# First-group rows tile by tile, w1 rounding shared by VectorE and GpSimd, conv loads ahead of the second group's rows

### What does this kernel compute?

```
x = x + xattn(ctx, layernorm(x))    # B=4, S=2048, D=512
#   memory = layernorm(x): rows are shifted (conv half by 19, short half by 77 rows), ctx goes
#   in at the end of the short half, a strided conv of the oldest rows (4 taps, 512x512) in the other
Wq = clip(round(W / (mean|W| + 1e-5)), -1, 1)        # for W1 (2048x512) and W2 (512x2048)
x = x + relu(layernorm(x) @ Wq1.T + b1) @ Wq2.T + b2
```

### Which lines change?

The first group's last three row slots come in three transfers, and VectorE waits for each tile alone. The split of the bias overflow (`split_over`) moves from between tile 0 and tile 1 into the layer-1 loop, behind chunk 8. ScalarE takes the second root after three w1 sums instead of four, and both sums of ScalarE and VectorE that stood between the parts of the tiles move: all four tiles are turned and split in a row. GpSimd makes signs for chunks 0 and 1 only and rounds chunks 4, 6, 8, 10 and 12 to 15; VectorE rounds chunks 2, 3, 5, 7, 9 and 11 itself. In the queue the four conv weight transfers stand ahead of the second group's rows, and each waits for the rounding of its own chunks on both engines. The warm-ups between the turns go; those between the threshold products are set anew.

```diff
 CHAIN_FIRST = 2
+CHAIN_REST = T + 1 - CHAIN_FIRST
...
-W1_SIGNS = 6
+W1_SIGNS = 2
+W1_POOL = (4, 6, 8, 10, 12, 13, 14, 15)
+OVER_AT = 8
 SIGN_SIZE = 0.5
 WARM_ROWS = 6
-WARM_TURN = 3
-W1_EARLY_SUMS = 4
-W1_TURN_SUMS = (None, 4, 5, None)
-W1_LAST_SUMS = (6, 7, 8)
-W1_LAST_WARM = (8, 1, 0)
+W1_EARLY_SUMS = 3
+W1_LAST_SUMS = (3, 4, 5, 7, 6, 8)
+W1_LAST_WARM = (2, 2, 6, 4, 2, 1)
 WARM_FIRST = 4
...
     chain_first = given("chain_first_rows", (P, C_ALL + CHAIN_FIRST * D))
-    chain_rest = given("chain_rest_rows", (P, (T + 1 - CHAIN_FIRST) * D))
+    chain_rest = given("chain_rest_rows", (CHAIN_REST, P, D))
     x = given("x_rows", (HALVES, P, TH * D))
...
             first = C_ALL + CHAIN_FIRST * D
             sp.dma_start(consts_chain[:, 0:first], chain_first).then_inc(chain_loaded[0], DMA)
-            sp.dma_start(consts_chain[:, first:], chain_rest).then_inc(chain_loaded[1], DMA)
+            for j in range(CHAIN_REST):
+                sp.dma_start(chain_rows[:, CHAIN_FIRST + j, :], chain_rest[j]).then_inc(chain_loaded[1 + j], DMA)
             for j, (f, n) in enumerate(zip(W1_FIRST, W1_PARTS)):
                 load_weights(w1_raw, w1, f, n, w1_loaded[j])
             sp.dma_start(conv_rows[:, :], windows).then_inc(windows_loaded, DMA)
...
             sp.wait_ge(zeros_made, 1)
             sp.dma_start(b2_sum[0:1, :], b2).then_inc(b2_loaded, DMA)
+            for k in range(CD):
+
+                if k == 0:
+                    sp.wait_ge(total_ready, 1)
+                    sp.wait_ge(w1_signs_made, W1_SIGNS)
+                by_pool = len([c for c in W1_POOL if c < (k + 1) * RATE])
+                sp.wait_ge(w1_dve_rounded, (k + 1) * RATE - W1_SIGNS - by_pool)
+                if by_pool > 0:
+                    sp.wait_ge(w1_pool_rounded, by_pool)
+                sp.dma_start(conv_wt[:, k * RATE:(k + 1) * RATE, :].rearrange("p r d -> p (r d)"), conv_w[k]).then_inc(
+                    conv_w_loaded[k], DMA)
             for j in range(HALVES):
                 load_memory(j)
             for j in range(HALVES):
                 load_x(j)
-            for k in range(CD):
-
-                if k == 0:
-                    sp.wait_ge(total_ready, 1)
-                sp.wait_ge(w1_signs_made, (k + 1) * RATE)
-                sp.dma_start(conv_wt[:, k * RATE:(k + 1) * RATE, :].rearrange("p r d -> p (r d)"), conv_w[k]).then_inc(
-                    conv_w_loaded[k], DMA)
             sp.wait_ge(z_ready, CF)
...
                     if c < W1_SIGNS:
                         nc.gpsimd.tensor_scalar(w1_q[:, c, :], w1_raw[:, c, :], 0.0, SIGN_SIZE, ALU.is_ge,
                                                 ALU.subtract).then_inc(w1_signs_made, 1)
-                        continue
-                    pool.wait_ge(inv_gamma_ready[0], 1)
-                    nc.gpsimd.tensor_scalar(w1_whole[:, c, :], w1_raw[:, c, :], inv_gamma[:, 0, 1:2], 1.0, ALU.mult,
-                                            ALU.min).then_inc(w1_signs_made, 1)
+                    elif c in W1_POOL:
+                        pool.wait_ge(inv_gamma_ready[0], 1)
+                        nc.gpsimd.tensor_scalar(w1_whole[:, c, :], w1_raw[:, c, :], inv_gamma[:, 0, 1:2], 1.0, ALU.mult,
+                                                ALU.min).then_inc(w1_pool_rounded, 1)
...
             nc.scalar.activation(std[:, 0, CONV:CONV + 1], eps[:, :], ACT.Sqrt)
             root(0, 0, 1, 1)
             root(0, 1, T, T)
-            for j in range(4):
+            for j in range(3):
                 abs_sum_w1(j)
             root(1, 0, T, 2 * T)
-            for j in range(4, 6):
+            for j in range(3, 5):
                 abs_sum_w1(j)
-            for t in range(T // 2):
+            for t in range(T):
                 first_parts(t, ph[t])
-            abs_sum_w1(6)
-            for t in range(T // 2, T):
-                first_parts(t, ph[t])
+            for j in range(5, 7):
+                abs_sum_w1(j)
             act.wait_ge(b1_capped, 1)
             for c in range(CF):
                 hidden_first(c)
...
                     inv_gamma_ready[0], 1)
+                dve.wait_ge(inv_gamma_ready[0], 1)
...
+            w1_done = [0]
+
             def quantise_w1(c, part=slice(0, D)):
+                if c >= W1_SIGNS:
+                    if c in W1_POOL:
+                        dve.wait_ge(w1_pool_rounded, W1_POOL.index(c) + 1)
+                    else:
+                        dve.wait_ge(w1_loaded[[f <= c < f + n for f, n in zip(W1_FIRST, W1_PARTS)].index(True)], DMA)
+                        w1_done[0] += 1
+                        nc.vector.tensor_scalar(w1_whole[:, c, :], w1_raw[:, c, :], inv_gamma[:, 0, 1:2], 1.0, ALU.mult,
+                                                ALU.min).then_inc(w1_dve_rounded, 1)
+                        dve.wait_ge(w1_dve_rounded, w1_done[0])
+                    return nc.vector.tensor_scalar(w1_q[:, c, :], w1_whole[:, c, :], -1.0, SIGN_SIZE, ALU.max, ALU.mult)
                 dve.wait_ge(w1_signs_made, c + 1)
-                if c >= W1_SIGNS:
-                    return nc.vector.tensor_scalar(w1_q[:, c, :], w1_whole[:, c, :], -1.0, SIGN_SIZE, ALU.max, ALU.mult)
                 sizes = w1_sizes[:, c * D:(c + 1) * D]
                 return nc.vector.scalar_tensor_tensor(w1_q[:, c, part], sizes[:, part], po[0][:, 0:1],
                                                       w1_q[:, c, part], ALU.is_gt, ALU.mult)
...
             add_memory(0, 0).then_inc(x1_made, 1)
             after(capped)
             nc.vector.tensor_scalar(b1_s[:, :], b1_s[:, :], SCALE, None, ALU.mult).then_inc(b1_capped, 1)
-            split_over()
-            dve.wait_ge(chain_loaded[1], DMA)
             for t in range(1, T):
+                dve.wait_ge(chain_loaded[t], DMA)
                 made = stats(0, t, memory(0, t))
                 if t > 1:
...
             inverse_root(1, 0, T, 3, SCALE)
             for t in range(T):
                 normalise(0, t)
-            for t in range(T // 2):
+            for t in range(T):
                 second_parts(t, ph[t])
             for j in DVE_PARTS[0]:
                 abs_sum_w1(j)
-            for t in range(T // 2, T):
-                second_parts(t, ph[t])
             dve.wait_ge(total_ready, 1)
             for first, end in W1_FIRST_CUTS:
...
             for c in range(CF):
                 hidden_first_rest(c)
+                if c == OVER_AT:
+                    split_over()
                 if c + WQ_LEAD < CF:
                     quantise_w1(c + WQ_LEAD).then_inc(w1_quant, 1)
...
             warm_up(WARM_ROWS)
             for j in range(W1_EARLY_SUMS):
                 w1_threshold(j)
-            for t, j in enumerate(W1_TURN_SUMS):
+            for t in range(T):
                 turn(t, ph[t])
-                warm_up(WARM_TURN)
-                if j is not None:
-                    w1_threshold(j)
             for j, count in zip(W1_LAST_SUMS, W1_LAST_WARM):
                 warm_up(count)
                 w1_threshold(j)
```

More of the change, by code:

```diff
@@ L209, in z_bank @@
             return ph[(c + 2 * g) % MM1_BANKS]
-        chain_loaded = [sem(f"chain_loaded{j}") for j in range(2)]
+        chain_loaded = [sem(f"chain_loaded{j}") for j in range(1 + CHAIN_REST)]
         xs_loaded = [sem(f"xs_loaded{j}") for j in range(HALVES)]
@@ L229, in xattn_ffn_program @@
         w2_parts_added = sem("w2_parts_added")
+        w1_pool_rounded = sem("w1_pool_rounded")
+        w1_dve_rounded = sem("w1_dve_rounded")
         total_ready = sem("total_ready")
@@ L1174 @@
             "chain_first_rows": np.ascontiguousarray(np.concatenate([consts, chain[:, :CHAIN_FIRST * D]], axis=1)),
-            "chain_rest_rows": np.ascontiguousarray(chain[:, CHAIN_FIRST * D:]),
+            "chain_rest_rows": np.ascontiguousarray(chain.reshape(P, T + 1, D)[:, CHAIN_FIRST:].transpose(1, 0, 2)),
             "x_rows": np.ascontiguousarray(tiles(x[b][rest[share]])),
```

### What did one profiled run look like?

How to read it: one execution, slowest core, us unless ns; L and a number is a source line. 1 busy time by engine, 2 the same in 40 slices (tenths; PEclk the granted TensorE clock), 3 DMA queues, 4 the chain that set the end, 5 groups by cost and what they waited for, 6 DMA issues and landing times.

```text
span 142.1 us, 2079 instructions; the slowest of 8 cores (139.8 to 142.1 us)
## 1 busy us (share of the span) xinstructions
PE 124.8 (88%) x747; PEld 70.6 (50%) x747; DVE 112.4 (79%) x243; ACT 85.7 (60%) x151; POOL 48.9 (34%) x37
## 2 busy tenths in 40 slices
PE   1000899999999999999999999999999999999992
PEld 1000579544444543344444434444444478888881
DVE  0089989995698864989989999969999899206971
ACT  4003869089999798689246008689999786900000
POOL 5009994299999900000000003000000000099900
PEclk9999999999999999999999999999999999999999
DMA  3999999999999862000001930000000000000573
GB/s 102 214 337 304 330 333 342 337 324 355 317 336 346 325 212 104 0 0 0 0 5 25 193 77 2 0 0 5 0 0 0 0 0 5 0 0 37 184 247 126
DMA packets 9563, 19.62 MB, mean 138 GB/s; under 512 B 4785, under 2 KB 5809, under 8 KB 8658
## 3 DMA queue, kind: packets, MB, share of 16 engines
q1 hardware_dynamic: 9554, 19.50, 43.2%
HBM read 16.35 MB, written 2.10 MB: 130 GB/s over the span
## 4 chain that ended last, share of the span: by engine, by line
PE 80%; DVE 13%; DMA 4%; issue 1%; ACT 0%
PE ph L961 39%; PE ph L974 10%; PE po L974 10%; PE ph L988 9%; PE po L988 6%; DMA consts_chain<-chain_first_rows 4%; DVE bn L532 3%; PE ps L1067 3%; PE ps L988 2%; DVE consts_chain L574 2%; DVE xs L580 2%; DVE xt_parts L585 1%; DVE wsum L611 1%; DVE mv L537 1%; DVE inv_b L544 0%
## 5 line engine op out<-in xcount | busy, mean ns | idle before, releaser
L961 PE MATMUL ph<-xt_parts,w_q 128*128 128x512 f16 x256 | 55.9, 379 | 0.2 <-DVE w_q L626 0.2
L961 PEld LDWEIGHTS ph<-xt_parts,w_q 128*128 128x128 f16 x256 | 24.9, 98 | 30.2 <-DVE xt_parts L585 0.5
L361 POOL TENSOR_SCALAR w_q<-w_raw,inv_gamma 128x512 int16<-128x512 f32 x10 | 22.7, 2281 | 4.4 <-DVE inv_gamma L597 4.4
L929 PE MATMUL ps<-ident 128*128 128x256 f16 x49 | 8.7, 333 | 12.0 <-DVE consts_chain L574 11.9
L371 POOL TENSOR_TENSOR x_rest<-x_rest,b_all 128x512 f32<-128x512 f32 x4 | 4.9, 1268 | 36.0 <-ACT b_all L513 36.0
L637 DVE TENSOR_TENSOR h_parts<-h,h_parts 128x512 f16<-128x512 f32 x16 | 12.1, 763 | 6.5 <-ACT h L438 6.5
L974 PE MATMUL ph<-w_q,h_parts 128*128 128x512 f16 x64 | 16.4, 379 | 0.0
L974 PE MATMUL po<-w_q,h_parts 128*128 128x512 f16 x64 | 16.4, 379 | 0.0
L357 POOL TENSOR_SCALAR w_q<-w_raw 128x512 f16<-128x512 f32 x6 | 12.2, 2055 | 8.1 <-DMA w_raw<-w 8.1
L434 ACT ACTIVATE h_parts<-ph,b_s 128x512 f16<-128x512 f32 x16 | 11.7, 730 | 5.4 <-PE ph L961 5.4
L366 POOL TENSOR_TENSOR b_sum<-b_sum,conv_t 128x512 f32<-128x512 f32 x1 | 1.3, 1277 | 36.7 <-DVE b_sum L654 36.7
(11 more groups left out here) (117 smaller groups left out, 212.1 us busy)
## 6 DMA issues: line engine op xcount, KB each, us to landing
w_raw<-w SPq DMA_DIRECT2D x9, 512.0 KB, 13.0
w_raw<-conv_w SPq DMA_DIRECT2D x4, 1024.0 KB, 13.4
w_raw<-w SPq DMA_DIRECT2D x3, 1024.0 KB, 19.9
xs<-memory_rows SPq DMA_DIRECT2D x2, 512.0 KB, 20.4
x_rest<-x_rows SPq DMA_DIRECT2D x2, 512.0 KB, 22.6
out_rows<-consts_chain SPq DMA_DIRECT2D x4, 256.0 KB, 2.5
consts_chain<-chain_rest_rows SPq DMA_DIRECT2D x1, 768.0 KB, 8.1
out_rows<-x_rest SPq DMA_DIRECT2D x3, 256.0 KB, 2.9
```

Source lines behind the costliest of these rows:

```text
L361: nc.gpsimd.tensor_scalar(w1_whole[:, c, :], w1_raw[:, c, :], inv_gamma[:, 0, 1:2], 1.0, ALU.mult, ALU.min).then_inc(w1_signs_made, 1)
L929: nc.tensor.matmul(ps[1][:, 0:2 * P], warm[:, 0:P], warm[:, :], start=True, stop=True)
L961: last = nc.tensor.matmul(z_bank(g, c)[:, :], w1_q[:, c, k * P:(k + 1) * P], part[:, k, :], start=(k == 0 and part is xt_hi), stop=(k == C ...
```

### What were the times without the change?

| what | value |
|---|---|
| median of 3 runs | 144.9 us (144.14 to 145.32) |
| the profiled execution's own time | 144.16 us, span 142.1 us on the slowest core (139.8 to 142.1) |
| granted TensorE clock, all 8 cores | 1.000 |
| busy: PE, DVE, ACT, POOL | 124.8, 112.4, 85.7, 48.9 us |
| chain that ended last, share of the span | PE 80%; DVE 13%; DMA 4%; issue 1% |
| first layer-1 product (L961) starts | 26.44 us |
| GpSimd roundings (L361) | 10, from 27.40 us, 22.66 us together, 2281 ns each |
| chain_rest_rows transfer | 768 KB, issued at 1.20 us, 8.1 us to landing |
| second group's rows issued | 17.87 to 23.51 us, medians 20.4 and 22.6 us to landing |
| conv weight transfers issued | 25.81 to 50.41 us, median 13.4 us to landing |

### Did it help?

The kernel now needs 1.3% more time.

The changed kernel takes 146.2 us (median of 11 runs, lowest 145.62) against 144.3 us for the kernel before in the same comparison: a ratio of 1.0134, with a 95% interval of 1.0094 to 1.0173. It is slower, by 1.3%. Medians are over all executions, while ratios and intervals leave out those in which the cores of a die ran slower whatever the kernel, so a ratio can differ a little from that of two medians. The profiled execution took 146.18 us, with a span of 144.4 us on the slowest core, core 1, and granted clocks of 0.998 to 1.000.

The account below looks back on a forecast made before the run. TensorE bounds the kernel almost alone from 26.44 us, VectorE sets the pace before, so only an earlier first layer-1 product wins: 144.9 - 0.5 = 144.4 us, with layer 1's added work fitting into waits; range 143.4 to 145.4.

Parts of the forecast that it names:

- when the rows land: Second group's rows, queued behind the conv weights: land near 57 to 58 us, about when VectorE first reads them.
- The room behind them: Behind VectorE's first read of the second group's rows: about 3 us of room for a late landing.
- The way to slower: VectorE late with chunks 12 to 15, then by late rows, stalls TensorE 2 us: 146.4 us; slower by over 1%: 0.12.
- The prologue: Ahead of the first layer-1 product: without the split there, that product comes at 25.9 us, 0.5 us gained.
- a shift of 1.0 us in VectorE's row: Ahead of the first product: without the split, VectorE's statistics, roots and normalisations move 1.0 us forward, not all arriving.
- w1's sums as the new last wait: Before the first quantising piece: VectorE's two w1 sums come last, with ScalarE's last sum ending about then, near 24.8 us.
- VectorE's additional work: Layer 1: six roundings of about 0.55 us, four in the loop (2.2 us), split 1.0 us, against 3.5 us of waits.
- chunk 13: Layer 1: quantised by 47.40 us, needed near 49.6; with 1 us more work and need 0.5 us earlier, just in time.
- The clock: TensorE's clock should stay at 1.000, since the warm-ups are moved, not removed.

### Why was the prediction wrong?

The forecast was 144.4 us, 0.5 us under the 144.9 us then on record for the kernel before. The kernel takes 146.2 us, 1.9 us over the 144.3 us that the kernel before takes in the same comparison.

**The main cause: the conv loads ahead of the second group's rows.** The conv weights overwrite w1's raw chunks and wait for their rounding, and SyncE issues in the order of the program. With the conv transfers ahead, the second group's rows are issued from 44.78 us on instead of from 17.87, behind a wait of 7.7 us for VectorE's rounding of chunk 11 and behind GpSimd's last chunk, rounded by 44.33 us; the queue moved 66 GB/s from 40 to 47 us, where it had moved 331 and 363 before. The rows landed at 61.3 us on the slowest core, and VectorE stood for 4.61 us. With the four row transfers put back ahead of the conv weights and all else as changed, the kernel took 143.48 us, a ratio of 0.9931 instead of 1.0134. These 2.7 us fit what core 1 lost behind the first product, 3.2 us, less the 0.5 us in layer 1 that are not the rows'. The same order put alone into the kernel before gave 149.87 us. The Trainium skill, "DMA: Bandwidth & Descriptors", section "Anatomy of one DMA — SWDGE (gpsimd) path", says that DMA engines do not wait on semaphores, but that the issuing sequencer does, before dispatch; the trace agrees for these transfers of SyncE, with a DMA share of 0.16 from 40 to 44 us, while SyncE waited.

**The step that failed: when the rows land.** The prediction let them land near 57 to 58 us, "about when VectorE first reads them". They landed at 57.5 to 61.3 us over the cores, against a VectorE that was free at 56.85 on core 1, the slowest. There the third conv transfer was issued at 43.90 us, and from then on the 4 MB of two conv and four row transfers took 17.4 us, that is 240 GB/s, not the full rate seen before: nothing moved until 46 us, then 311 GB/s did for 13 us, and the last transfer landed 2.3 us behind that.

**The room behind them was sized for one place, and a smaller one counted.** The prediction gave about 3 us of room behind a late landing. At TensorE's first wait for w2's chunks, 0.85 us long with VectorE 4.61 us late, it was 3.8 us. At the turned rows it was 2.9 us: before, the last of them landed at 83.70 us on core 7 and were needed at 86.63. On core 0, VectorE waited 2.53 us and TensorE lost nothing at w2's chunks, but 0.95 us at the turned rows, whose transfers took up to 5.2 us there instead of 3.3. Over the whole way only 1.3 to 2.1 us of VectorE's lateness were absorbed. It is one lateness that shows at ever tighter places: on core 1 VectorE was 5.2 us late, nearly fully busy and unable to catch up for 33 us, and TensorE's waits of 0.85, 0.58 and 0.75 us took it step by step to 3.2 us behind.

**The way to slower came near in its number.** The prediction priced it at 146.4 us and gave slower by over 1% a chance of 12%: VectorE late with w1's chunks 12 to 15, then held up by the late rows, 2 us of TensorE's waits together. The second half happened and makes these 2.2 us of waits on core 1 by itself; no wait for a w1 chunk is listed. So the cause was named and its number is close, in part by luck, and the forecast itself left it out.

**The prologue was right in direction and about in size.** Forecast were a shift of 1.0 us in VectorE's row, w1's sums as the new last wait, and 0.5 us gained. Measured in the changed kernel, as a mean over the cores: first product at 24.29 us instead of 25.09, 0.8 us sooner; counted from the first statistics, which takes the landing of the first rows out, 19.08 instead of 19.79, 0.7 us. Two more executions with the same prologue, one with the rows put back ahead of the conv weights and one with w1's rounding put back too, give 19.41 and 19.44, so 0.38 and 0.35 us. Each is one execution, and what makes the spread is not shown. VectorE did wait for the total behind its last w1 sum, 0.55 us. The part carried alone gave 143.68 us, a ratio of 0.9959 (0.9927 to 0.9991). Moving the overflow split without the new order gave no gain (ratio 0.9995, 0.9942 to 1.0049): on three of eight cores the second root then stood behind a late w1 sum and VectorE waited about 1 us for it. What the new order gives without the moved split was not run.

**VectorE's additional work: chunks in time, one wait missed.** The prediction looked at chunk 13 and found it just in time; the trace shows no wait of TensorE for a w1 chunk in layer 1. What was missed is w2's total, which TensorE takes between chunks 11 and 12: VectorE's part of it started at 46.43 us, TensorE's at 46.63, and the stretch from the first product to chunk 12 grew from 21.33 to 21.80 us, 0.47 us. The four roundings inside the loop took 2.8 us (0.47, 0.92, 0.91 and 0.47), not 2.2. With the rounding put back on GpSimd, and the rows ahead of the conv weights in both kernels, the stretch from the first product to the end was 0.6 us shorter in the profiled executions, but the timed runs show no loss: 143.68 us without the rounding on VectorE and 143.48 us with it.

**The clock** stayed at 0.998 to 1.000 in the profiled execution, as forecast. The warm-ups were said to be moved and not removed; there are 45 of these matmuls instead of 49.

### What carries over to other kernels?

Ask of every transfer in an in-order queue what the one ahead of it waits for: a load without a condition of its own doesn't belong behind loads that wait for compute, since it inherits their wait and the queue runs dry meanwhile. When loads are reordered, work out the landing from the issue time that the last gate allows and the rate seen with a queue just refilled (here 240 GB/s from issue to landing, not 331 to 363), and compare it with when the reader is free. Where a busy engine feeds the critical one all along, it does not make up a late start: subtract from its lateness the smallest room on the whole way (here 5.2 - 2.0 = 3.2 us), and not that of the first place where it is needed (3.8 us).

### What did the runs show of the hardware?

VectorE's operations with GpSimd at rest were shorter. The four normalisations of 128x512 fp32 took 2.49 us together beside GpSimd's signs and 1.92 us with GpSimd idle (core 1, before and after). The roundings on VectorE took either 0.47 to 0.48 or 0.91 to 0.92 us beside GpSimd's roundings. The Trainium skill, "SBUF — State Buffer", section "Who interferes with whom", says that `tensor_scalar` can enter modes in which VectorE and GpSimd contend for a shared port pair, the later one waiting for the whole instruction. A wait of that length is not seen here: on core 1 VectorE's rounding from 28.20 to 28.68 us ran wholly within one of GpSimd's, from 26.54 to 29.14 us. What makes the others longer no run took apart.

TensorE's clock fell behind a gap in the prologue too. With the rows put back ahead of the conv weights, on core 5, TensorE waited 1.90 us for w1's sixth sum, with little work around it. ScalarE, which makes that sum behind its four copies, had waited 1.15 us for the load of w1's fourth part; the granted clock by stretch was

```profile
19.00:22.00 3.00, 1.43 (x15) 1.08 (x12) 2.19 (x4) 3.00 (x7) 0.00 (x0) 1.00 1.03 378
22.00:24.00 2.00, 1.67 (x12) 1.53 (x13) 1.48 (x3) 1.32 (x4) 0.00 (x0) 0.73 1.02 338
24.00:26.00 2.00, 2.00 (x10) 1.33 (x11) 1.25 (x5) 0.00 (x0) 0.00 (x0) 0.50 1.00 332
```

and the first 96 layer-1 matmuls took 21.49 us instead of 20.97. The other cores of that execution show 0.999 to 1.000. In the kernel before with the conv weights put ahead of the rows, a wait of 3.11 us for w2's chunks on core 7 was followed by four matmuls in 1.89 and four in 1.71 us instead of 1.03, at a granted clock of 0.57 from 64 to 68 us; on core 2 a wait of 2.90 us left the clock at 1.000.
